# Low parts in halves, ids rounded on one engine, dense vectors loaded transposed, and a new order of the grams, in a DLRM tower kernel

## What was changed

- The low parts are made in two halves of 4 chunks for every pair; the second half comes after the first four `hot` of that pair. It was so for the first pair only.
- VectorE converts both rows of the first ids; ScalarE converted one of them. One more warm-up matmul precedes. The clearing of part of Z moves from VectorE to GpSimd.
- The dense vectors come already transposed (laid out on the host) in one load to dT, and ScalarE copies dT into XT once, after the second pair. Their four transposes and the four copies of PSUM to dT are gone, and the 14 gathered tables make batches of 4, 4, 4 and 2 in place of 4, 4, 4 and 3 with the dense one.
- The order at the end: the rest of the last pair stands between the grams of tile 0 and of tile 1, the first batch of tile 3 behind the grams of tile 2, and its last two batches around the last quarter of layer one of tile 1. Tile 0 is fetched from the scratch before tile 1 is saved.
- For tiles whose predecessor ends late, the wait for y moves from layer two to layer three.

```diff
 RAWS = 5
-WARM = (8, 8)
+WARM = (9, 8)
 F32 = mybir.dt.float32
...
 DENSE = SLOT_OF[-1]
-BASE = 2 * sum(first == 0 for _, first in PAIRS)
+BASE = DENSE + 1
...
-def turns(t):
-    start = 2 * sum(t >= first for _, first in PAIRS)
-    return [range(b, min(b + 4, NVEC)) for b in range(start, NVEC, 4)]
+TURNS = [range(b, min(b + 4, NVEC)) for b in range(BASE, NVEC, 4)]
...
 def program():
-    rows = {t: [("rows", t, b) for b in range(len(turns(t)))] for t in range(TILES)}
+    rows = {t: [("rows", t, b) for b in range(len(TURNS))] for t in range(TILES)}
     after_pair = {0: rows[0][:1], 1: rows[0][1:3], 2: rows[0][3:] + rows[1][:1], 3: rows[1][1:2], 4: rows[1][2:]}
...
     for i in range(NP - 1):
-        steps += [("pair", i, 0), ("high", i + 1), ("low", i + 1), ("hot", i + 1, 0), ("pair", i, 1), ("hot", i + 1, 1)]
-        steps += after_pair[i][:1] + [("pairout", i)] + after_pair[i][1:]
+        steps += [("pair", i, 0), ("high", i + 1), ("low", i + 1, 0), ("hot", i + 1, 0)]
+        steps += [("pair", i, 1), ("low", i + 1, 1), ("hot", i + 1, 1)]
+        steps += after_pair[i][:1] + [("pairout", i)] + after_pair[i][1:] + [("dense",)] * (i == 1)
     gram = {t: [("gram", t, k) for k in range(NK)] for t in range(TILES)}
-    one = {t: [("one", t)] for t in range(TILES)}
+    one = {t: [("one", t, u) for u in range(UC)] for t in range(TILES)}
     two = {t: [("two", t)] for t in range(TILES)}
     three = {t: [("three", t)] for t in range(TILES)}
-    steps += [("last", 0, range(CH))] + rows[2][:1] + [("lastout", 0)] + rows[2][1:2] + [("last", 1, range(HALF))]
-    steps += gram[0] + gram[1] + [("last", 1, range(HALF, CH))] + rows[2][2:] + [("lastout", 1), ("add",)] + rows[3][:1]
-    steps += gram[2] + one[0] + rows[3][1:2] + two[0] + one[1] + rows[3][2:] + three[0]
+    steps += [("last", 0, range(CH))] + rows[2][:1] + [("lastout", 0), ("last", 1, range(HALF))] + rows[2][1:2]
+    steps += gram[0] + [("last", 1, range(HALF, CH))] + rows[2][2:] + [("lastout", 1), ("add",)]
+    steps += gram[1] + gram[2] + rows[3][:1] + one[0] + rows[3][1:2] + two[0]
+    steps += one[1][:-1] + rows[3][2:3] + one[1][-1:] + rows[3][3:] + three[0]
     steps += gram[3] + two[1] + one[2] + three[1] + two[2] + three[2] + one[3] + two[3] + three[3]
...
-def part_done(n, half=1):
+def high_done(n, half=1):
     return 2 * half + n + 1 if n < 2 else n + 3
+def low_done(n, half=1):
+    return 4 * (n // 2) + 2 * half + n % 2 + 1
...
                 if n >= RAWS:
-                    sp.wait_ge(low_set, part_done(n - RAWS))
+                    sp.wait_ge(low_set, low_done(n - RAWS))
                 sp.dma_start(raw[:, n % RAWS], hot_tables[n]).then_inc(raw_in[n % RAWS], 16)
-            def load_dense(t):
-                if t >= 2:
-                    sp.wait_ge(dense_set, t - 1)
-                sp.dma_start(vecs[:, t % 2, DENSE - BASE, :], dense[t * P:(t + 1) * P, :]).then_inc(dense_in[t], 16)
...
             load_raw(2)
-            load_dense(0)
             load_raw(3)
-            load_dense(1)
             load_raw(4)
+            sp.dma_start(dT[:], dense).then_inc(dense_in, 16)
             sp.dma_start(w1d_sb[:], w1[:, KT:KT + 2, :]).then_inc(w1d_in, 16)
...
             sp.dma_start(w3_sb[:], w3).then_inc(w3_in, 16)
-            for t in range(2, TILES):
-                load_dense(t)
             sp.wait_ge(pads_set, 1)
...
             save(0)
+            fetch(0)
             save(1)
-            fetch(0)
             fetch(1)
...
                                base=0, pattern=[[-1, P]], channel_multiplier=1).then_inc(ident_set, 1)
+            pool.wait_ge(ident_set, 2)
+            pool.memset(Z[96:128, :, :, KT - 1, :], 0.0).then_inc(pads_set, 1)
             pool.wait_ge(ids_in, 16)
             for t in range(TILES):
-                for b, slots in enumerate(turns(t)):
+                for b, slots in enumerate(TURNS):
                     if t >= 2:
-                        before = max(n for n, s in enumerate(ROWS) if s[1] == t - 2
-                                     and set(turns(t - 2)[s[2]]) & set(slots))
-                        pool.wait_ge(turned, before + 1)
+                        pool.wait_ge(turned, ROWS.index(("rows", t - 2, b)) + 1)
                     for slot in slots:
-                        if slot != DENSE:
-                            f = SLOT_VEC[slot] - 1
-                            pool.indirect_dma_start(
-                                vecs[:, t % 2, slot - BASE, :], None, tables[f],
-                                bass.IndirectOffsetOnAxis(ap=idx[:, t, f:f + 1], axis=0),
-                            ).then_inc(gathered[t][b], 16)
+                        f = SLOT_VEC[slot] - 1
+                        pool.indirect_dma_start(
+                            vecs[:, t % 2, slot - BASE, :], None, tables[f],
+                            bass.IndirectOffsetOnAxis(ap=idx[:, t, f:f + 1], axis=0),
+                        ).then_inc(gathered[t][b], 16)
...
                 return
-            slots = turns(t)[b]
+            slots = TURNS[b]
             ps = bank[ROW_BANKS[n % 2]]
             eng.wait_ge(turned, n + 1)
-            if DENSE in slots:
-                copy(dT[:, t], ps[:, DENSE - slots[0], :].rearrange("p (g j) -> p j g", j=QUAD)).then_inc(dense_set, 1)
             copy(XT[:, t, :, slots[0]:slots[-1] + 1],
...
             dve.memset(ids_r.bitcast(F32), 0.0).then_inc(ids_cleared, 1)
+            dve.wait_ge(ids_cleared, 1)
             dve.wait_ge(row_set, 2)
...
-            def low_part(i):
+            def low_half(i, h):
+                part = slice(HALF * h, HALF * (h + 1))
                 for s in range(2):
                     n = 2 * i + s
-                    dve.wait_ge(high_set, part_done(n))
-                    dve.tensor_tensor(low[:, i % 2, s], raw[:, n % RAWS], high[:, i % 2, s].bitcast(F32),
+                    dve.wait_ge(high_set, high_done(n, h))
+                    dve.tensor_tensor(low[:, i % 2, s, part], raw[:, n % RAWS, part], high[:, i % 2, s, part].bitcast(F32),
                                       ALU.subtract).then_inc(low_set, 1)
...
             def start():
-                dve.wait_ge(first_ids_in[0], 16)
-                dve.wait_ge(ids_cleared, 1)
-                copy(ids_r[0:1, 0, :], ids_i[0:1, :]).then_inc(ids_round[0], 1)
+                for s in range(2):
+                    dve.wait_ge(first_ids_in[s], 16)
+                    copy(ids_r[32 * s:32 * s + 1, s, :], ids_i[32 * s:32 * s + 1, :]).then_inc(ids_round, 1)
                 for n in GRAM_BANKS[1:]:
                     dve.memset(bank[n][:], 0.0).then_inc(gram_cleared, 1)
-                dve.memset(Z[96:128, :, :, KT - 1, :], 0.0).then_inc(pads_set, 1)
                 dve.wait_ge(ids_spread, 2)
...
                 dve.wait_ge(hot_id_set, 2)
-                for h in range(2):
-                    chunks = range(HALF * h, HALF * (h + 1))
-                    for c in chunks[:EARLY] if h == 0 else []:
-                        first_hot(c)
-                    for s in range(2):
-                        dve.wait_ge(high_set, part_done(s, h))
-                        part = slice(chunks[0], chunks[-1] + 1)
-                        dve.tensor_tensor(low[:, 0, s, part], raw[:, s, part], high[:, 0, s, part].bitcast(F32),
-                                          ALU.subtract).then_inc(low_set, 1)
-                    for c in chunks[EARLY:] if h == 0 else chunks:
-                        first_hot(c)
+                for c in range(EARLY):
+                    first_hot(c)
+                low_half(0, 0)
+                for c in range(EARLY, HALF):
+                    first_hot(c)
+                low_half(0, 1)
+                for c in range(HALF, CH):
+                    first_hot(c)
...
             def start():
-                act.wait_ge(first_ids_in[1], 16)
-                act.wait_ge(ids_cleared, 1)
-                copy(ids_r[32:33, 1, :], ids_i[32:33, :]).then_inc(ids_round[1], 1)
                 act.wait_ge(ids_spread, 1)
...
                     empty_pair(*at)
+                if kind == "dense":
+                    act.wait_ge(dense_in, 16)
+                    copy(XT[:, :, :, DENSE].rearrange("p t (g j) -> p t j g", j=QUAD), dT[:]).then_inc(dense_set, 1)
                 if kind == "add":
...
                         pe.wait_ge(hot_set, CH * i + c + 1)
-                    if c == 0 or (i == 0 and c == HALF):
-                        pe.wait_ge(high_set if part is high else low_set, part_done(2 * i + s, c // HALF))
+                    if c in (0, HALF):
+                        done = (high_done if part is high else low_done)(2 * i + s, c // HALF)
+                        pe.wait_ge(high_set if part is high else low_set, done)
                     mm = nc.tensor.matmul(
...
                         for s in range(2):
-                            if h == 0 and c == 0:
```

(61 more changed lines are left out.)

## What the kernel has to compute

```python
e = stack([tbl_f[ids[:, f]] for f in range(26)], axis=1)      # 512 x 26 x 128, float32
all_vecs = concatenate([dense[:, None, :], e], axis=1)        # 512 x 27 x 128
inter = einsum('bnd,bmd->bnm', all_vecs, all_vecs)            # 27 x 27 products per example
z = concatenate([dense, inter[:, rows, cols]], axis=1)        # rows, cols = triu_indices(27, k=1)
h = concatenate([z, dense], axis=1)
h = maximum(h @ W_top1 + b_top1, 0)                           # 607 -> 512
h = maximum(h @ W_top2 + b_top2, 0)                           # 512 -> 256
y = h @ W_top3                                                # 256 -> 1
```

## Where the time went without the edit

| what | value |
|---|---|
| median of 3 runs | 104.88 us (104.8 to 105.05) |
| the profiled execution: its time, its span | 104.76 us, 103.0 us |
| TensorE busy | 97.0 us (94%) |
| VectorE busy | 65.9 us (64%) |
| ScalarE busy | 41.8 us (41%) |
| GpSimd busy | 59.5 us (58%) |
| `low<-raw,high` 128x1024 on VectorE, x10 | 1213 ns each |
| `XT` from PSUM on ScalarE, x25 of up to 128x512 | 913 ns each (mean) |
| `bank_ps<-ident,vecs`, the transposes, x60 | 274 ns each, 8.3 us busy in all |
| granted clock of TensorE | full in all 40 slices |

### One profiled run, no edit

The page is one execution under the profiler, slowest core; times in us unless marked ns, Lnnn a source line. Parts: engine busy times, 40 slices in busy tenths (PEclk is TensorE's granted clock), DMA queues, the critical chain, the costliest instruction groups (busy, mean ns, idle before and its releaser), DMA issues.

```text
span 103.0 us, 2459 instructions
## 1 busy us (share of the span) xinstructions
PE 97.0 (94%) x1022; PEld 86.9 (84%) x1022; DVE 65.9 (64%) x105; ACT 41.8 (41%) x61; POOL 59.5 (58%) x63
## 2 busy tenths in 40 slices
PE   5799999999999999999999999699999899989991
PEld 5587888888888888888989999599999799978991
DVE  5699999999989999999960332572121533124131
ACT  0980623953972980970936232404222222100200
POOL 2777778778777777778777777777773000000000
PEclk9999999999999999999999999999999999999999
DMA  1999999949949938995111236764623002330000
GB/s 44 217 374 393 379 369 212 393 161 229 376 153 231 368 127 216 406 362 155 48 51 51 67 79 192 194 158 109 196 62 104 19 6 59 91 72 0 7 0 3
DMA packets 9152, 17.33 MB, mean 168 GB/s; under 512 B 4334, under 2 KB 4978, under 8 KB 9140
## 3 DMA queue, kind: packets, MB, share of 16 engines
q1 hardware_dynamic: 7058, 12.97, 39.2%
q0 software_dynamic: 1792, 3.67, 12.3%
q10 hardware_dynamic: 290, 0.53, 1.5%
HBM read 15.61 MB, written 1.55 MB: 167 GB/s over the span
## 4 chain that ended last, share of the span: by engine, by line
POOL 46%; PE 31%; issue 14%; DMA 5%; DVE 1%; ACT 1%; POOLq 0%
POOL vecs L315 46%; PE bank_ps L601 14%; PE bank_ps L618 7%; PE bank_ps L580 7%; DMA vecs<-tbl,idx 3%; PE bank_ps L559 2%; DMA idx<-ids 2%; PE bank_ps L629 1%; DVE h2T L416 1%; ACT XT L454 1%; DVE ids_y L421 0%; POOLq L135 0%
## 5 line engine op out<-in xcount | busy, mean ns | idle before, releaser
L315 POOL DMA_INDIRECT vecs<-tbl,idx x56 | 58.8, 1050 | 18.1 <-issue 16.5
L380 DVE TENSOR_SCALAR hot<-hot_id,row 128x1024 fp32r<-128x1024 int32 x40 | 27.2, 748 | 0.0
L454 ACT ACTIVATE XT<-bank_ps 128x512 f32<-128x512 f32 (+2 forms) x25 | 19.9, 913 | 16.2 <-PE bank_ps L559 16.2
L524 PE MATMUL bank_ps<-hot,high 128*128 128x512 f32 x80 | 26.3, 414 | 0.0
L524 PE MATMUL bank_ps<-hot,low 128*128 128x512 f32 x80 | 25.8, 408 | 0.0
L524 PEld LDWEIGHTS bank_ps<-hot,low 128*128 128x128 f32 x80 | 15.9, 198 | 3.5
L524 PEld LDWEIGHTS bank_ps<-hot,high 128*128 128x128 f32 x80 | 15.5, 200 | 3.3 <-DVE hot L391 0.3
L454 ACT ACTIVATE high<-raw 128x1024 fp32r<-128x1024 f32 (+1 forms) x14 | 12.7, 956 | 4.0 <-DMA raw<-hot_tables 4.0
L580 PE MATMUL bank_ps<-XT 128*54 128x54 f32 x512 | 13.4, 214 | 0.4 <-ACT XT L454 0.4
L580 PEld LDWEIGHTS bank_ps<-XT 128*54 128x54 f32 x512 | 13.1, 130 | 0.8 <-issue 0.7
L601 PE MATMUL bank_ps<-Z,w_sb 128*128 128x128 f32 x96 | 13.3, 275 | 0.0
(11 more groups left out here) (39 smaller groups left out, 67.4 us busy)
## 6 DMA issues: line engine op xcount, KB each, us to landing
raw<-hot_tables SPq DMA_DIRECT2D x10, 512.0 KB, 6.9
hot_id<-hot_ids SPq DMA_DIRECT2D x5, 512.0 KB, 4.6
scratch<-GT SPq DMA_DIRECT2D x16, 94.5 KB
vecs<-tbl,idx POOLq DMA_INDIRECT x56, 4.1
w_sb<-w SPq DMA_DIRECT2D x1, 768.0 KB, 7.4
Z<-scratch SPq DMA_DIRECT2D x16, 39.0 KB
raw<-hot_tables ACTq DMA_DIRECT2D x2, 256.0 KB, 4.0
raw<-hot_tables SPq DMA_DIRECT2D x2, 256.0 KB, 4.4
```

The costliest lines, as they stand in the source:

```text
L315: pool.indirect_dma_start(vecs[:, t % 2, slot - BASE, :], None, tables[f], bass.IndirectOffsetOnAxis(ap=idx[:, t, f:f + 1], axis=0),).then ...
L380: dve.tensor_scalar(hot[:, c, :, first * P:], hot_id[:, i % 2, :, first * P:], row[:, c:c + 1], None, ALU.is_equal).then_inc(hot_set, 1)
L454: return nc.scalar.activation(o, i, ACT.Copy)
L524: mm = nc.tensor.matmul(bank[PAIR_BANKS[i % 2][s]][:, first:, :].rearrange("p t b -> p (t b)"), part[:, i % 2, s, c, :], hot[:, c, s, firs ...
```

## Expected

The prediction took VectorE's chain to bound the pairs and TensorE the rest. It summed 0.5 us lost and 2.0 won (1.8 from waits, 0.2 from transposes) to 1.5 us net, 103.4 us, range 102.4 to 104.2.

## Measured

Change in run time: -1.6%.

| | before | after |
|---|---|---|
| ratio of the lower runs | 1 | 0.9843, 95% interval 0.9818 to 0.9867 |
| median of all runs | 104.81 us (20 runs, 104.56 to 105.08) | 104.42 us (20 runs, 102.24 to 106.88) |
| profiled execution: time, span | 104.76, 103.0 us | 103.91, 102.1 us |
| GpSimd: start of the last gather | 77.47 us | 74.27 us |

The changed kernel is 1.6% faster by the ratio (0.9843 times 104.81 is 103.2 us). That ratio compares the runs within 1.5% of each kernel's fastest, which are all 20 of before but only 5 of the 20 of after (102.24 to 103.54 us). The runs of after spread over 4.6 us where those of before lie within 0.5, so that the median of all is only 0.4 us lower.

A forecast was written before the change was run, and what follows sets the result against it.

The forecast's parts named there:

- VectorE's chain bounds the pairs, and the first half of the last pair ends 0.5 us later: In the pairs: VectorE's chain of hot and low sets TensorE's pace; the first half of the last pair ends 0.5 us later.
- 0.7 won: At the start: with both id rows converted on VectorE, the first hot comes about 0.7 us earlier.
- 0.65 and 0.7 lost: In the pairs: second start-ups of halved low cost VectorE 0.65 us; ScalarE's dense copy ahead of high costs some 0.7 more.
- The wait of 1.02 us for gathered rows is covered by the grams: Behind the pairs: the grams of tile 1 cover TensorE's 1.02 us wait for gathered rows.
- The 0.51 us before layer two goes with the wait for y: Before layer two: TensorE's 0.51 us wait goes together with the wait for y.
- The 0.36 us before the last gram mostly goes: Before the last gram: most of 0.36 us goes, as the last batch has only two vectors and stands earlier.
- The round trip of tile 1 may not arrive in time: Before layer one: scratch trips of tiles 0 and 1 come late, TensorE idles 2 us, 105.3 us; slower overall given 0.05.
- two transposes: Behind the pairs, at tiles 2 and 3: two transposes fewer, about 0.11 us each, save 0.2 us.

## Looking back

### Why the time was predicted rightly, and where the steps missed

The forecast was 103.4 us; the ratio 0.9843 puts the changed kernel at 103.2. It came about partly by other steps than those of the forecast, and by the median of all runs, 104.42 us, it would have been too low: that lies above the range given, 102.4 to 104.2.

**The main cause.** The gain lies behind the pairs and comes from two parts of the change that need each other. Making VectorE's low parts in halves keeps GpSimd's gathers from being held up: the last gather starts at 74.27 instead of 77.47 us. The new order of the end covers TensorE's wait of 1.02 us for gathered rows with grams, but wants the rows of tile 2 2.9 us earlier. With halves alone in the kernel before the ratio was 0.9994; with all of the change but the halves it was 0.9991, and TensorE waited 2.0 us for gathers. With both it was 0.9843. The traces say the same of the stretch from the end of the first half of the last pair to the end: 49.73 us before, 49.21 with halves alone, 50.39 with all but the halves, 48.37 with both. The size is less sure than the cause: the medians of all runs of these four kernels are 104.81, 104.60, 105.16 and 104.42 us. The new order was not tried without the other parts of the change (the ids, the load of the dense vectors, the wait for y), nor they without it; that it is the order which needs the halves is read from the waits.

**"VectorE's chain bounds the pairs, and the first half of the last pair ends 0.5 us later."** Right in the profiled runs: 53.73 against 53.27 us. Part of that is luck. TensorE's matmuls turned fast in the opening at about 10.2 us in this trace, at about 11.8 in that of before; in a kernel whose pairs are the same as in the changed one but where they turned at about 11.7, this half ended at 54.27 us, 1.0 later than before. And the terms given, 0.7 won and 0.65 and 0.7 lost, add up to 0.65 us, not to 0.5. The terms themselves held roughly. The first `hot` came 0.69 us earlier (5.17 against 5.86). Four halves take 2.4 us from start to start where two whole low parts take 2.27, and whole low parts put back brought the last `hot` 0.7 us forward. ScalarE's copy of the dense vectors took 1.22 us where 1.0 was assumed, and VectorE waited 0.51 and 0.24 us behind it (0.33 us, then none, before); with the copy moved into ScalarE's idle time the half ended at 52.86 us. The Trainium skill ("VectorE: DVE Perf Modes", section "The TRN2 errata — SBUF-src ops pay a fixed extra latency per instruction") gives (N+151)/0.96 ns for an fp32 addition of two tensors, 691 ns for 512 elements; the trace has 0.69 us for a half, here a subtraction, so it agrees.

**"The wait of 1.02 us for gathered rows is covered by the grams."** The wait went, but this reason is only half of it. The same order with whole low parts waits 0.62 and 1.36 us for gathers, more than before. The step took the gathers as given and overlooked that VectorE's instructions set their pace: in the kernel before, GpSimd's chain was 46% of the chain that ended last, and three times a gather started just inside a whole low part and took 1.97 us. The Trainium skill ("SBUF — State Buffer", "Who interferes with whom") says that a VectorE instruction with two inputs in SBUF contends with a GpSimd instruction that reads SBUF. The traces agree: the low part reads two tensors, the gather reads its ids, and a gather that starts inside a low part, whole or half, and more than 0.1 us before its end, ends 0.82 to 0.83 us behind it. The same section reports a probe in which a two-tensor operation didn't stall a DMA from GpSimd; for these gathers the measurement decides, and they are stalled.

**"The 0.51 us before layer two goes with the wait for y."** Right: layer two of tile 2 follows layer three of tile 1 without a gap (90.54, then 90.98 us).

**"The 0.36 us before the last gram mostly goes."** Missed: 0.28 us are left. The batch of two vectors is copied in 0.48 us, that of three in 0.55, and it stands directly ahead of layer three, so there is no more work than before to cover it.

**"The round trip of tile 1 may not arrive in time" was kept out of the sum, as the strongest rival, at 2 us.** TensorE waited 0.77 us for it in the profiled run. Without the round trip for tiles 0 and 1 (their layer one multiplied the dense vectors instead) the median was 102.74 us instead of 104.42, and the runs spread over 1.0 us instead of 4.6. So the rival was not an alternative but a term, of 0.3% by the ratios and 1.7 us in the median; it should have been in the sum, and 12 of the 20 runs lie above the range. It is not the whole of the variation: with the round trip kept and only the copy of the dense vectors moved, the median fell by 1.1 us too, to 103.32. The fetch of tile 1 is issued at 72.13 us, behind the fetch of tile 0 (64.81) and the save of tile 1 (67.22) in one queue, and it is there at 76.7, when TensorE has wanted it since 75.96. The kernel with the rest of the pair behind both grams issued it at 72.22, though that gram was copied out 2.3 us earlier: the queue's order, not the gram, sets this time. That order is a part of the change: the kernel before issued both saves ahead of both fetches and had issued the last fetch of the two by 71.08 us. The changed kernel with the old order of the queue was not run.

**Why the kernel before was so even.** Its tail started when a chain of gathers had landed, and the layers behind that have no wait of varying length. What went faster or slower in the pairs was taken up by the wait of 1.02 us. With that wait gone, by halved low parts alone, the runs of the kernel before spread over 1.2 us. The changed kernel has no such place: with the round trip taken out its runs spread over 1.0 us, and with the copy of the dense vectors moved as well over 0.35 (102.30 to 102.65 us). That the one wait absorbed the variation fits these runs and is read from the traces; no run tried it by itself.

**The sum once more**, from the traces of the kernels before and after: head 0.46 us lost; tail 1.02 (gathers), 0.51 (y), 0.08 (last gram) and about 0.2 (two transposes) won, 0.77 (round trip) lost. That makes 0.6 us won, and the spans differ by 0.9; 0.3 us, in small steps between the stages, are left unexplained. Two of the 20 runs, the slowest (106.34 and 106.88 us), had a mean granted clock of 0.984 where all others had 0.998 or more; no trace of such a run exists, so its cause stays open.

### What to carry to other kernels

When two engines meet in memory, the length of one instruction is also a cost to the other: cutting each low part, 1.2 us with two inputs, in two cost VectorE 0.13 us per pair of tables and started GpSimd's last gather 3.2 us sooner. Before crediting a new order with covering a wait, ask what supplies that wait and whether the order also wants it sooner. And removing a wait that took up variation uncovers the next one: a round trip through HBM from which the new order takes the slack belongs in the sum, not among the rivals.

### What the runs showed of the hardware

A gather that GpSimd issues is held up by a VectorE instruction that reads two tensors from SBUF, for most of what is left of that instruction: one that starts just inside a whole low part takes 1.97 us in place of 0.94 to 1.03, one inside a half 1.26.

The moment at which TensorE's matmuls turn fast in the opening differs from trace to trace though the work ahead is nearly the same. The distance of matmuls of 512 columns drops from 0.43 us (the 1.2 GHz level) to 0.23 us (the 2.4 GHz level), while the profile gives the granted clock as 1.00 throughout. TensorE was busy without a gap from about 6 us on in both traces below. In the changed kernel:

```profile
8.12 1.91 PE L516 MATMUL bank_ps<-hot,low 128*128 128x512 f32 x4
9.82 0.87 PE L516 MATMUL bank_ps<-hot,high 128*128 128x512 f32 x2
10.53 0.62 PE L516 MATMUL bank_ps<-hot,low 128*128 128x512 f32 x2
```

and with the rest of the pair behind both grams, where nothing in the opening differs:

```profile
10.37 1.05 PE L516 MATMUL bank_ps<-hot,low 128*128 128x512 f32 x2
11.22 0.86 PE L516 MATMUL bank_ps<-hot,high 128*128 128x512 f32 x2
11.92 0.63 PE L516 MATMUL bank_ps<-hot,low 128*128 128x512 f32 x2
```

The change comes at about 10.2 us in the one and at about 11.7 in the other; the first half of the last pair ended 0.54 us later in the second (53.73 and 54.27). With the copy of the dense vectors moved, turns at about 10.1 and 11.9 us went with ends at 52.86 and 53.52. The waits suggest the way: TensorE's later pairs make ScalarE's copies and then the high parts later, for which VectorE waits 0.51 us in the first trace and 0.88 in the second. That the turn is the cause of the later end is read from these four traces; no run changed the turn by itself. With whole low parts the turn came at about 8.6 us.
